# Local attention: one negated maximum, the exponential's bias for half of the heads, the token split as a stage of its own, and merged output operations

## The chip, the cores and the metric

The program runs on one core of one Trainium2 chip. The metric is the device time of one execution in microseconds (us), from the first to the last instruction and what lies around them. Times are medians of several executions. TensorE runs the matmuls, VectorE (DVE), ScalarE (ACT) and GpSimd (POOL) the rest, SyncE (SP) issues the transfers.

## The reference, cut to what matters

There are 32 sequences of 128 tokens with 128 features. A cross-attention with 16 heads of 8 features comes first, with a layer norm on either side, and then two layers of local attention with a gated feed-forward network. In these layers (8 heads of 64 features, window 64, so that a sequence of 128 tokens is one banded 128 x 128 score matrix per head):

```python
h = shift_token(x)                       # half of the features moved by one token
q, k, v = split(h @ wqkv)                # 3 x 512 columns
q, k = l2norm(q) * qs, l2norm(k) * ksc
q, k = rotary_xpos(q, k)
sim = where(mask, -max, (q * 8.0) @ k.T) # QK_SCALE = 8
o = softmax(sim) @ v
x = x + o @ wo
h = layernorm(shift_token(x)) * lg + lb
a, g = split(h @ w1 + b1)
x = x + (a * gelu(g)) @ w2 + b2
```

## The kernel before, in words

The work unit is one sequence: a tile with its 128 tokens on the partitions. All engines run the same outer loop `for t in range(END)` with END = 171. In every step each engine runs the stages of the cross-attention (`step_x`), and of local attention (`step_l`) and feed-forward (`step_f`) of either layer, whose tile `t - lag` exists. So a step works on several tiles, each in another stage. Layer 0 of local attention starts at step 35, when the cross-attention still has five steps to go, the feed-forward of layer 0 at step 66, with the last tile of local attention's first stage, and layer 1 at steps 102 and 133.

Local attention has five stages, one step apart: L_PROJ (tokens transposed, split into a high and a low part, and multiplied by the weights of q and k), L_ROT (rotary, norms, and v), L_SCORE (q and k transposed, scores, softmax numerator), L_WEIGH (probabilities transposed, times v, normalised) and L_OUT (transposed, output matmul, residual). Inside a step the order on each engine is written out by hand, and every instruction waits on semaphores for what it reads and for the buffers that it overwrites. An engine takes its instructions strictly in that order.

The order in a full step of local attention:
- PE (lines 600 to 620): `qk_T` (L531, 8 transposes), `prob_T(0)` (L560), `tokens_T` (L483), `prob_T(1)`, `o_T` (L582), `scores` (L542 the band mask, L547), `project_qk` (L488 to L490), `weigh(0)`, `weigh(1)` (L572), `project_out` (L596), `project_v` (L488 again).
- ACT (837 to 854): `qk_T` (L821, the copy out of PSUM), `tokens_T` (L772, L773), `prob_T(0)`, `prob_T(1)` (L782), `o_T` (L835), `high_part` (L790), `raw_qk` (L798), `square_qk` (L805), `exps(0)`, `exps(1)` (L829), `value` (L813).
- DVE (1165 to 1186): `squares` (L1093), `cosines` (L1083), `clamp` (L1101), `split_tokens` (L1069, L1073), `add_sines` (L1109), `maxima(0)`, `maxima(1)` (L1127), `subtract(0)`, `subtract(1)` (L1136), `unit_norm` (L1118), `inv_sums` twice (L1145), `o_norm` twice (L1153), `residual` (L1163).
- POOL: `rotary` (L1344, two halves) and `inv_norm` (L1353).

`project_qk` of a tile waits for `high_part` and `split_tokens` of the same tile, which wait for its `tokens_T`: three engines within the same step. `qk_T` on PE waits for `unit_norm`; `scores` for ACT's copy of `qk_T`; `raw_qk` for `project_qk`; `rotary` for `raw_qk`; `squares` for `square_qk`; `inv_norm` for `clamp`; `unit_norm` for `inv_norm`. The scores of the eight heads lie in two PSUM banks of four heads; the softmax takes each bank's maxima, subtracts them on DVE and exponentiates in SBUF with the factor 8 as the activation's scale.

Of the kernel before, what the change touches and what calls it, by code (L numbers as in the profile page):

```python
# [30 lines left out]
L_OFFSET = 3  # L31
L_AFTER_F = 4
# [3 lines left out]
def build(nc, ins, out):  # L36
# [12 lines left out]
    SCALE_L = 8.0  # L49
# [24 lines left out]
    FB_SHIFT, FB_T, FB_UP, FB_DOWN = 4, 5, ((0, 1), (2, 7)), 3  # L74
# [6 lines left out]
    for _ in range(LAYERS):  # L81
        L_AT.append(at)
        F_AT.append(at + NS - 1)
        at = F_AT[-1] + NS + L_AFTER_F
# [3 lines left out]
    with ExitStack() as ctx:  # L88
# [3 lines left out]
        def signal(name, per=1):  # L92
# [115 lines left out]
        l_s, l_max, l_sub, l_exp, l_pt, l_ptc, l_pv, l_rsum, l_o = (  # L208
            signal(n, HL // CH) for n in ("l_s", "l_max", "l_sub", "l_exp", "l_pt", "l_ptc", "l_pv", "l_rsum", "l_o"))
# [16 lines left out]
        def bc(ap, shape):  # L226
            return ap.to_broadcast(shape)

# [96 lines left out]
        def _(eng):  # L325
# [143 lines left out]
            def step_l(layer, t):  # L469
                active = within(t)  # L470

                def tokens_T():
                    s = t - L_PROJ
# [4 lines left out]
                    if layer == 0 and s == 0:  # L478
                        eng.wait_ge(x_topc.sem, after(x_topc, NS - 1))
                        eng.wait_ge(x_v.sem, after(x_v, NS - 2))  # L480
                    if layer == 0 and s == 1:
                        eng.wait_ge(x_v.sem, after(x_v, NS - 1))
                    eng.transpose(ps[:, LB_HT, 0:128], y_all[:, s, :], ident[:, :]).then_inc(l_ht.sem, 1)  # L483
# [8 lines left out]
                def project_qk():  # L492
# [32 lines left out]
                def qk_T():  # L525
# [26 lines left out]
                def prob_T(c):  # L552
                    s = t - L_WEIGH
                    g = layer * NS + s
                    eng.wait_ge(l_exp.sem, after(l_exp, g, c + 1))
                    eng.wait_ge(l_o.sem, after(l_o, g - 1, c + 1))
                    if layer == 0 and s == 0:
                        eng.wait_ge(x_res.sem, after(x_res, NS - 1))
                    for h in range(c * CH, (c + 1) * CH):
# [4 lines left out]
                def weigh(c):  # L564
                    s = t - L_WEIGH
                    g = layer * NS + s
                    eng.wait_ge(l_ptc.sem, after(l_ptc, g, c + 1))
                    if c == 0:
# [33 lines left out]
                if active(L_WEIGH):  # L602
                    prob_T(0)
                if active(L_PROJ):
                    tokens_T()
                if active(L_WEIGH):
                    prob_T(1)
# [6 lines left out]
                if active(L_WEIGH):  # L614
                    weigh(0)
                    weigh(1)
# [5 lines left out]
            def step_f(layer, t):  # L622
# [20 lines left out]
                def expand():  # L643
# [4 lines left out]
                    if s == 0:  # L648
                        eng.wait_ge(wf_in, (layer + 1) * (16 * N_WF_IN))
                        eng.wait_ge(l_sub.sem, after(l_sub, g + NS - 1))  # L650
                    if s == 1:
# [40 lines left out]
        def _(eng):  # L692
            begin(eng, x_ht, x_kr, x_v, x_topc, x_exp, l_htc, l_hi, l_raw, l_sq, l_v, l_qktc, l_exp, l_ptc, l_otc,
# [66 lines left out]
            def step_l(layer, t):  # L760
                active = within(t)

                def tokens_T():

                    s = t - L_PROJ
# [6 lines left out]
                    eng.activation(hTl[0:H, b, :], ps[0:H, LB_HT, 0:128], ACT.Copy).then_inc(l_htc.sem, 1)  # L772
                    eng.activation(hTl[H:D, b, 1:128], ps[H:D, LB_HT, 0:127], ACT.Copy).then_inc(l_htc.sem, 1)  # L773

                def prob_T(c):
                    s = t - L_WEIGH
                    g = layer * NS + s
                    eng.wait_ge(l_pt.sem, after(l_pt, g, c + 1))
                    eng.wait_ge(l_pv.sem, after(l_pv, g - 1, c + 1))
# [5 lines left out]
                def high_part():  # L785
                    s = t - L_PROJ
# [52 lines left out]
                if active(L_PROJ):  # L839
                    tokens_T()  # L840
                if active(L_WEIGH):
                    prob_T(0)
                    prob_T(1)
                if active(L_OUT):
                    o_T()
                if active(L_PROJ):
# [55 lines left out]
        def _(eng):  # L902
# [157 lines left out]
            def step_l(layer, t):  # L1060
                active = within(t)

                def split_tokens():
                    s = t - L_PROJ
# [58 lines left out]
                def maxima(c):  # L1123
                    s = t - L_SCORE
                    g, b = layer * NS + s, s % 2
                    eng.wait_ge(l_s.sem, after(l_s, g, c + 1))
                    eng.tensor_reduce(top[:, b, c * CH:(c + 1) * CH],  # L1127
                                      ps[:, LB_S + c, :].rearrange("p (h k) -> p h k", k=128), AX.X, ALU.max)\
                       .then_inc(l_max.sem, 1)

                def subtract(c):
                    s = t - L_SCORE
                    g, b = layer * NS + s, s % 2
                    eng.wait_ge(l_max.sem, after(l_max, g, c + 1))
                    eng.wait_ge(l_pt.sem, after(l_pt, g - 2, c + 1))
                    eng.tensor_tensor(prob[:, b, c * CH:(c + 1) * CH, :],  # L1136
                                      ps[:, LB_S + c, :].rearrange("p (h k) -> p h k", k=128),
# [314 lines left out]
```

## Time and profile before

| | us |
|---|---|
| median of 3 runs | 1039.98 (1038.76 to 1045.75) |
| the profiled execution: its own time | 1039.04 |
| its span, first to last instruction | 1037.3 |
| busy in the span: PE, DVE, ACT, POOL | 957.3, 887.9, 639.5, 567.8 |

Profiled times are from one execution. A row of the timeline gives the start from the span's first instruction, the duration, the engine, the line of the kernel, the operation with what it writes and reads, a count where equal neighbours were merged, and in brackets the idle time of the engine before it and what ended it. A row of a group gives count, busy time, mean duration of one, and the idle time before them.

### The profile page before, as it was taken

How to read it: one execution, taken by the hardware profiler on the slowest of the kernel's cores; microseconds unless marked ns; L12 is line 12 of the kernel's file. 1: busy time of each engine (PE TensorE's matmuls, PEld its weight loads, DVE VectorE, ACT ScalarE, POOL GpSimd, SP SyncE). 2: the span in 40 equal slices, each digit the busy share in tenths (PEclk: the TensorE clock that was granted, in tenths of full speed). 3: DMA queues.
4: the chain of work that ended last, by engine and by line, in shares of the span. 5: the costliest groups of instructions: out<-in, count | busy, mean ns of one | idle time of the engine just before them, and what ended most of it. 6: DMA issues, size and time to landing. Idle time of an engine off the chain costs nothing.

```text
span 1037.3 us, 32761 instructions
## 1 busy us (share of the span) xinstructions
PE 957.3 (92%) x12390; PEld 834.7 (80%) x12390; DVE 887.9 (86%) x2021; ACT 639.5 (62%) x1291; POOL 567.8 (55%) x616
## 2 busy tenths in 40 slices
PE   4999999999969999999999899789999999998998
PEld 3888889888747777777777799667777777777998
DVE  3688888888589999999999677699999999997775
ACT  2344444444447777777777666477777777775664
POOL 2444444444257766666667333376766666664553
PEclk9999999999989999999999999899999999999999
DMA  7100100000000000000000000000000000000011
GB/s 215 47 3 3 33 8 3 3 3 3 3 2 1 2 3 1 2 2 2 2 2 2 12 2 2 21 1 2 2 2 2 2 2 3 1 2 1 22 33 32
DMA packets 17754, 12.60 MB, mean 12 GB/s; under 512 B 4884, under 2 KB 16064, under 8 KB 17600
## 3 DMA queue, kind: packets, MB, share of 16 engines
q1 hardware_dynamic: 17600, 10.50, 3.7%
q8 instruction: 102, 1.67, 0.7%
q14 instruction: 52, 0.43, 0.1%
HBM read 8.40 MB, written 2.10 MB: 10 GB/s over the span
## 4 chain that ended last, share of the span: by engine, by line
PE 37%; POOL 37%; issue 21%; DVE 3%; ACT 1%; SPq 1%; DMA 0%; POOLq 0%; DVEq 0%
POOL t L1344 19%; POOL rn L1353 18%; PE ps L656 7%; PE ps L397 5%; PE ps L446 5%; PE ps L352 4%; PE ps L343 4%; PE ps L671 4%; PE ps L394 2%; PE ps L633 1%; PE ps L641 1%; PE ps L416 1%; PE ps L422 1%; DVE top L967 0%; PE ps L596 0%
## 5 line engine op out<-in xcount | busy, mean ns | idle before, releaser
L1344 POOL TENSOR_TENSOR t<-raw,tab 128x512 f32<-128x512 f32 x128 | 195.6, 1548 | 99.8 <-ACT raw L798 89.7
L1353 POOL TENSOR_TENSOR rn<-ssc,nhalf 128x16 f32<-128x16 f32 x64 | 187.8, 2934 | 82.0 <-DVE ssc L1101 81.9
L710 ACT ACTIVATE probX<-ps 128x1024 f32<-128x1024 f32 x64 | 65.5, 1024 | 123.2 <-PE ps L352 123.2
L798 ACT ACTIVATE raw<-ps 128x1024 f32<-128x1024 f32 x64 | 65.6, 1024 | 116.4 <-PE ps L490 116.4
L488 PE MATMUL ps<-wr,hr 128*128 128x512 f32 x192 | 87.1, 454 | 39.7 <-issue 25.8
L656 PE MATMUL ps<-hTf,w 128*128 128x128 f32 (+1 forms) x768 | 98.6, 278 | 0.0
L1223 DVE SCALAR_TENSOR_TENSOR hid<-ps,b,gate 128x128 f32<-128x128 f32 (+1 forms) x192 | 58.6, 342 | 41.7 <-PE ps L656 38.9
L352 PE MATMUL ps<-qT,kT 32*128 32x128 f32 x1024 | 91.9, 296 | 0.0
L1374 POOL TENSOR_TENSOR rstd<-ve,nhalf 128x1 f32<-128x1 f32 x64 | 36.1, 565 | 100.8 <-DVE ve L1203 100.8
L656 PEld LDWEIGHTS ps<-hTf,w 128*128 128x128 f32 (+1 forms) x768 | 88.1, 179 | 0.0
L1288 POOL TENSOR_TENSOR kT<-kraw,tabx 128x512 f32<-128x512 f32 x32 | 40.5, 1267 | 86.5 <-ACT kraw L718 86.5
L1127 DVE TENSOR_REDUCE top<-ps 128x4 f32<-128x512 f32 x128 | 82.0, 682 | 6.1 <-PE ps L547 6.0
L1083 DVE TENSOR_TENSOR t<-raw,tab 128x1024 f32<-128x1024 f32 x64 | 86.5, 1352 | 0.0
L967 DVE TENSOR_REDUCE top<-ps 128x8 f32<-128x1024 f32 x64 | 77.2, 1206 | 10.1 <-PE ps L343 10.1
L547 PEld LDWEIGHTS ps<-kT 64*128 64x128 f32 x1024 | 62.1, 187 | 27.1 <-issue 27.1
L572 PEld LDWEIGHTS ps<-vl,probX 128*64 128x64 f32 x2048 | 65.6, 139 | 22.0 <-issue 21.1
L1118 DVE TENSOR_TENSOR rot<-t,rn 128x1024 f32<-128x1024 f32 x64 | 79.8, 1247 | 3.4 <-issue 3.4
L1136 DVE TENSOR_TENSOR qT<-ps,top 128x512 f32<-128x512 f32 x128 | 81.8, 681 | 0.0
L488 PEld LDWEIGHTS ps<-wr,hr 128*128 128x128 f32 x192 | 37.1, 193 | 53.4 <-issue 33.9
L821 ACT ACTIVATE kT<-ps 128x1024 f32<-128x1024 f32 x64 | 65.7, 1027 | 23.0 <-PE ps L531 23.0
L829 ACT ACTIVATE qT<-qT 128x512 f32<-128x512 f32 x128 | 74.0, 633 | 9.0 <-DVE qT L1136 9.0
L1093 DVE TENSOR_REDUCE ss<-sq 128x16 f32<-128x1024 f32 x64 | 77.4, 1209 | 2.2 <-ACT sq L805 2.2
(134 smaller groups left out, 2753.0 us busy)
## 6 DMA issues: line engine op xcount, KB each, us to landing
out_dram<-x_all SPq DMA_DIRECT2D x8, 256.0 KB, 2.3
wqkv<-L_ffn_wqkv_dram SPq DMA_DIRECT2D x2, 768.0 KB, 7.1
w<-L_ffn_w_dram SPq DMA_DIRECT2D x2, 341.0 KB
x_all<-x_dram SPq DMA_DIRECT2D x1, 512.0 KB, 5.5
y_all<-ctx_dram SPq DMA_DIRECT2D x1, 512.0 KB, 6.7
wol<-L_ffn_wo_dram SPq DMA_DIRECT2D x2, 256.0 KB, 4.4
x_all<-x_dram SPq DMA_DIRECT2D x1, 256.0 KB, 3.5
y_all<-ctx_dram SPq DMA_DIRECT2D x1, 256.0 KB, 4.0
```

What stands on the lines that cost most here:

```text
L352: return eng.matmul(ps[:, j, n * 128:(n + 1) * 128], kT[r, b, n, :], qT[r, b, n, :], start=False, stop=True)
L488: eng.matmul(dst, hr[:, b, 0, :], wr[:, 0, w], start=True, stop=False)
L656: mm = eng.matmul(ps[0:rows(j), FB_UP[b][half], j * 128:(j + 1) * 128], w1[:, lo:lo + rows(j)], hTf[:, b, :], start=True, stop=True)
L829: eng.activation(p, p, ACT.Exp, scale=SCALE_L).then_inc(l_exp.sem, 1)
L967: eng.tensor_reduce(top[:, s % 2, 8 * half:8 * half + 8], ps[:, 2 * half:2 * half + 2, :].rearrange("p a (n k) -> p (a n) k", k=128), AX.X ...
L1083: eng.tensor_tensor(t1[:, b, :, :].rearrange("p a (h d) -> p a h d", d=DL), raw[:, b, :, :].rearrange("p a (h d) -> p a h d", d=DL), bc(ta ...
L1093: eng.tensor_reduce(ss[:, b, :], sq[:, :].rearrange("p (h d) -> p h d", d=DL), AX.X, ALU.add)\
L1118: eng.tensor_tensor(rot[:, b, :].rearrange("p (h d) -> p h d", d=DL), t1[:, b, :, :].rearrange("p a (h d) -> p (a h) d", d=DL), bc(rn[:, b ...
L1127: eng.tensor_reduce(top[:, b, c * CH:(c + 1) * CH], ps[:, LB_S + c, :].rearrange("p (h k) -> p h k", k=128), AX.X, ALU.max)\
L1136: eng.tensor_tensor(prob[:, b, c * CH:(c + 1) * CH, :], ps[:, LB_S + c, :].rearrange("p (h k) -> p h k", k=128), bc(top[:, b, c * CH:(c + ...
L1344: eng.tensor_tensor(w[:, :, :, dst], r[:, :, :, src], bc(tab[:, 1:4:2, dst].unsqueeze(2), [128, 2, HL, H2]), ALU.mult)\
L1353: eng.tensor_tensor(rn[:, b, :], ssc[:, b, :], nhalf[:, :], ALU.pow).then_inc(l_rn.sem, 1)
```

## The change

- Token transposition, split and high part form a stage L_HT, one step ahead of L_PROJ. Local attention starts one step earlier and the other stages stay at the steps where they were (END is 171 again). The transposed tokens move to PSUM bank 2 (bank 4 for the first two tiles), the probabilities to banks 6 and 7.
- The maxima of all eight heads come from one instruction that writes them negated. DVE adds them to four heads; for the other four ACT reads the scores from PSUM and takes the negated maximum as the exponential's bias, one instruction a head. The factor 8 moves from the exponential into the rotary table of q.
- ACT runs the biased exponentials between `raw_qk` and `square_qk`, and the other exponential after `square_qk`. PE and ACT take the second bank's probabilities first.
- `inv_sums` and `o_norm` are one instruction each, over both banks.
- On DVE `clamp` stands right behind `squares`, and `split_tokens` behind `add_sines`.

```diff
-L_OFFSET = 3
-L_AFTER_F = 4
+L_OFFSET = 2
+L_AFTER_F = 3
...
-    L_PROJ, L_ROT, L_SCORE, L_WEIGH, L_OUT = range(5)
+    L_HT, L_PROJ, L_ROT, L_SCORE, L_WEIGH, L_OUT = range(6)
...
-    LB_HT, LB_QK, LB_V, LB_S, LB_P = 6, 4, 3, 0, (2, 7)
+    LB_HT, LB_QK, LB_V, LB_S, LB_P = 2, 4, 3, 0, (6, 7)
...
                     if s == 0:
                         eng.wait_ge(w_split, (layer + 1) * 2)
                         if layer == 0:
+                            eng.wait_ge(l_htc.sem, after(l_htc, 1))
...
                     eng.wait_ge(l_sub.sem, after(l_sub, g - 1))
+                    eng.wait_ge(l_exp1.sem, after(l_exp1, g - 1))
...
-                def exps(c):
+                def exps_biased():
                     s = t - L_SCORE
                     g, b = layer * NS + s, s % 2
-                    eng.wait_ge(l_sub.sem, after(l_sub, g, c + 1))
-                    p = prob[:, b, c * CH:(c + 1) * CH, :].rearrange("p a b -> p (a b)")
-                    eng.activation(p, p, ACT.Exp, scale=SCALE_L).then_inc(l_exp.sem, 1)
+                    eng.wait_ge(l_max.sem, after(l_max, g))
+                    eng.wait_ge(l_pt.sem, after(l_pt, g - 2))
+                    for i in range(CH):
+                        h = CH + i
+                        eng.activation(prob[:, b, h, :], ps[:, LB_S + 1, i * 128:(i + 1) * 128], ACT.Exp,
+                                       bias=top[:, b, h:h + 1]).then_inc(l_exp1.sem, 1)
+
+                def exps():
...
+                    eng.wait_ge(l_sub.sem, after(l_sub, g))
+                    p = prob[:, b, 0:CH, :].rearrange("p a b -> p (a b)")
+                    eng.activation(p, p, ACT.Exp).then_inc(l_exp0.sem, 1)
...
                 if active(L_OUT):
                     o_T()
+                if active(L_HT):
+                    high_part()
                 if active(L_PROJ):
-                    high_part()
                     raw_qk()
+                if active(L_SCORE):
+                    exps_biased()
+                if active(L_PROJ):
                     square_qk()
                 if active(L_SCORE):
-                    exps(0)
-                    exps(1)
+                    exps()
...
+                    eng.tensor_reduce(top[:, b, 0:HL], ps[:, LB_S:LB_S + 2, :].rearrange("p c (h k) -> p (c h) k", k=128),
+                                      AX.X, ALU.max, negate=True).then_inc(l_max.sem, 1)
...
+                    eng.tensor_tensor(prob[:, b, 0:CH, :], ps[:, LB_S, :].rearrange("p (h k) -> p h k", k=128),
+                                      bc(top[:, b, 0:CH].unsqueeze(2), [128, CH, 128]), ALU.add).then_inc(l_sub.sem, 1)
...
                 if active(L_ROT):
                     squares()
+                    clamp()
                     cosines()
-                    clamp()
-                if active(L_PROJ):
+                    add_sines()
+                if active(L_HT):
                     split_tokens()
-                if active(L_ROT):
-                    add_sines()
                 if active(L_SCORE):
-                    maxima(0)
-                    maxima(1)
-                    subtract(0)
-                    subtract(1)
+                    maxima()
+                    subtract()
                 if active(L_ROT):
                     unit_norm()
                 if active(L_WEIGH):
-                    inv_sums(0)
-                    inv_sums(1)
-                    o_norm(0)
-                    o_norm(1)
+                    inv_sums()
+                    o_norm()
...
-    ropel = np.stack([cos * scale, sin * scale, cos / scale, sin / scale], axis=1)
+    ropel = np.stack([8 * cos * scale, 8 * sin * scale, cos / scale, sin / scale], axis=1)
```

## Rows read from the trace of the kernel before

**Rows 1.** The page, busy time, share of the span and instructions of each engine.

```profile
PE 957.3 (92%) x12390; PEld 834.7 (80%) x12390; DVE 887.9 (86%) x2021; ACT 639.5 (62%) x1291; POOL 567.8 (55%) x616
```

**Rows 2.** Groups by line and form: busy us, mean ns, idle before and releasers.

```profile
L488 PE MATMUL ps<-wr,hr 128*128 128x512 f32 x192 | 87.1, 454 | 39.7 <-issue 25.8 <-DVE hr L1073 9.2 <-ACT hr L790 4.6
```

**Rows 3.** Timeline of one full step of layer 0, PE and ACT.

```profile
492.74 1.03 ACT L821 ACTIVATE kT<-ps 128x1024 f32<-128x1024 f32 x1 [0.28 <-PE ps L531]
...
493.96 0.59 PE L542 MATMUL ps<-bandm,identb 128*128 128x512 bf16 x2
...
494.48 1.16 PE L547 MATMUL ps<-kT 64*128 64x128 f32 x16
...
495.68 0.32 ACT L790 ACTIVATE hr<-hhi 128x128 fp32r<-128x128 f32 x1
...
496.11 0.47 PE L488 MATMUL ps<-wr,hr 128*128 128x512 f32 x1 [0.46 <-issue]
...
497.77 1.03 ACT L798 ACTIVATE raw<-ps 128x1024 f32<-128x1024 f32 x1 [1.76 <-PE ps L490]
...
498.69 1.02 ACT L805 ACTIVATE sq<-ps 128x1024 f32<-128x1024 f32 x1
...
499.59 1.15 ACT L829 ACTIVATE qT<-qT 128x512 f32<-128x512 f32 x2
...
501.51 1.03 ACT L821 ACTIVATE kT<-ps 128x1024 f32<-128x1024 f32 x1 [0.28 <-PE ps L531]
```

**Rows 4.** Timeline of the same step, DVE and POOL.

```profile
494.09 0.16 DVE L1101 TENSOR_SCALAR ssc<-ss 128x16 f32<-128x16 f32 x1
...
494.25 0.23 DVE L1069 TENSOR_SCALAR hhi<-hTl 128x128 int32<-128x128 int32 x1
...
494.51 0.29 DVE L1073 TENSOR_TENSOR hr<-hTl,hhi 128x128 fp32r<-128x128 f32 x1
...
495.85 1.28 DVE L1127 TENSOR_REDUCE top<-ps 128x4 f32<-128x512 f32 x2
...
497.05 1.28 DVE L1136 TENSOR_TENSOR qT<-ps,top 128x512 f32<-128x512 f32 x2
...
498.24 1.22 DVE L1118 TENSOR_TENSOR rot<-t,rn 128x1024 f32<-128x1024 f32 x1
...
498.87 2.97 POOL L1344 TENSOR_TENSOR t<-raw,tab 128x512 f32<-128x512 f32 x2 [1.65 <-ACT raw L798]
499.38 0.24 DVE L1145 RECIPROCAL rsum<-ps 128x4 f32<-128x4 f32 x2
499.59 0.76 DVE L1153 TENSOR_TENSOR o_sb<-ps,rsum 128x256 f32<-128x256 f32 x2
...
500.26 0.28 DVE L1163 TENSOR_TENSOR y_all<-ps,y_all 128x128 f32<-128x128 f32 x1
...
501.58 1.34 DVE L1083 TENSOR_TENSOR t<-raw,tab 128x1024 f32<-128x1024 f32 x1
```

**Rows 5.** Timeline of PE in a last step of layer 0, without projection.

```profile
564.54 1.16 PE L547 MATMUL ps<-kT 64*128 64x128 f32 x16
...
565.63 1.15 PE L572 MATMUL ps<-vl,probX 128*64 128x65 f32 x32
```

**Rows 6.** Timeline of ACT in the feed-forward, its activations with a bias operand.

```profile
587.04 0.87 ACT L882 ACTIVATE gate<-ps,b 128x128 f32<-128x128 f32 x3
587.81 0.45 ACT L873 ACTIVATE hTf<-ps,lgb 128x128 f32<-128x128 f32 x1
```

**Rows 7.** Groups by line and form: the feed-forward's gate activation, whole span.

```profile
L882 ACT ACTIVATE gate<-ps,b 128x128 f32<-128x128 f32 x128 | 40.0, 364 | 19.8 <-PE ps L656 19.7
```

**Rows 8.** Timeline of an early step of layer 1: POOL, DVE and PE.

```profile
679.19 3.49 POOL L1344 TENSOR_TENSOR t<-raw,tab 128x512 f32<-128x512 f32 x2 [0.76 <-ACT raw L798]
679.35 2.18 DVE L1118 TENSOR_TENSOR rot<-t,rn 128x1024 f32<-128x1024 f32 x1
...
681.58 1.09 PE L531 MATMUL ps<-ident,rot 128*128 128x128 f32 x8 [2.84 <-DVE rot L1118]
```

More of the change, by code:

```diff
@@ L227, in bc, with ht_bank @@
             return ap.to_broadcast(shape)
+        def ht_bank(g):
+            return LB_QK if g < 2 else LB_HT
         def within(t):
@@ L478, in tokens_T @@
                     if layer == 0 and s == 0:
[L479 to L483, printed above, removed]
+                        eng.wait_ge(x_q.sem, after(x_q, NS - 1))
+                    if layer == 0 and s == 2:
+                        eng.wait_ge(x_exp.sem, after(x_exp, NS - 1, 1))
+                    eng.transpose(ps[:, ht_bank(g), 0:128], y_all[:, s, :], ident[:, :]).then_inc(l_ht.sem, 1)
                 def project(dst, b, c):
@@ L554, in prob_T @@
                     g = layer * NS + s
-                    eng.wait_ge(l_exp.sem, after(l_exp, g, c + 1))
-                    eng.wait_ge(l_o.sem, after(l_o, g - 1, c + 1))
+                    if c == 0:
+                        eng.wait_ge(l_exp0.sem, after(l_exp0, g))
+                    else:
+                        eng.wait_ge(l_exp1.sem, after(l_exp1, g))
+                    eng.wait_ge(l_o.sem, after(l_o, g - 1))
                     if layer == 0 and s == 0:
                         eng.wait_ge(x_res.sem, after(x_res, NS - 1))
+                        eng.wait_ge(x_v.sem, after(x_v, NS - 1))
                     for h in range(c * CH, (c + 1) * CH):
@@ L566, in weigh @@
                     g = layer * NS + s
-                    eng.wait_ge(l_ptc.sem, after(l_ptc, g, c + 1))
-                    if c == 0:
+                    eng.wait_ge(l_ptc.sem, after(l_ptc, g, 2 - c))
+                    if c == 1:
                         eng.wait_ge(l_v.sem, after(l_v, g))
@@ L650, in expand @@
                         eng.wait_ge(l_sub.sem, after(l_sub, g + NS - 1))
+                        eng.wait_ge(l_exp1.sem, after(l_exp1, g + NS - 1))
                     if s == 1:
@@ L771, in tokens_T @@
                     H = D // 2
-                    eng.activation(hTl[0:H, b, :], ps[0:H, LB_HT, 0:128], ACT.Copy).then_inc(l_htc.sem, 1)
-                    eng.activation(hTl[H:D, b, 1:128], ps[H:D, LB_HT, 0:127], ACT.Copy).then_inc(l_htc.sem, 1)
+                    eng.activation(hTl[0:H, b, :], ps[0:H, ht_bank(g), 0:128], ACT.Copy).then_inc(l_htc.sem, 1)
+                    eng.activation(hTl[H:D, b, 1:128], ps[H:D, ht_bank(g), 0:127], ACT.Copy).then_inc(l_htc.sem, 1)
                 def prob_T(c):
@@ L777, in prob_T @@
                     g = layer * NS + s
-                    eng.wait_ge(l_pt.sem, after(l_pt, g, c + 1))
-                    eng.wait_ge(l_pv.sem, after(l_pv, g - 1, c + 1))
+                    eng.wait_ge(l_pt.sem, after(l_pt, g, 2 - c))
+                    eng.wait_ge(l_pv.sem, after(l_pv, g - 1, 2 - c))
                     if layer == 0 and s == 0:
@@ L1121, in unit_norm, with maxima @@
                        .then_inc(l_rot.sem, 1)
-                def maxima(c):
+                def maxima():
                     s = t - L_SCORE
                     g, b = layer * NS + s, s % 2
[L1126 to L1131, printed above, removed]
+                    eng.wait_ge(l_s.sem, after(l_s, g))
+                    eng.wait_ge(l_exp1.sem, after(l_exp1, g - 2))
+                    eng.tensor_reduce(top[:, b, 0:HL], ps[:, LB_S:LB_S + 2, :].rearrange("p c (h k) -> p (c h) k", k=128),
+                                      AX.X, ALU.max, negate=True).then_inc(l_max.sem, 1)
@@ L1141, in inv_sums, with out_halves @@
-                def inv_sums(c):
+                    eng.wait_ge(l_max.sem, after(l_max, g))
+                    eng.wait_ge(l_pt.sem, after(l_pt, g - 2))
+                    eng.tensor_tensor(prob[:, b, 0:CH, :], ps[:, LB_S, :].rearrange("p (h k) -> p h k", k=128),
+                                      bc(top[:, b, 0:CH].unsqueeze(2), [128, CH, 128]), ALU.add).then_inc(l_sub.sem, 1)
+                def out_halves():
+                    return ps[:, LB_P[0]:LB_P[1] + 1, 0:CH * (DL + 1)]\
+                        .rearrange("p c (h d) -> p c h d", d=DL + 1)
```

58 lines of the change are left out of this document (27 added, 31 removed).

## Prediction

> **What bounds the kernel now.** I read the page's busy shares first: PE is busy for 92% of the span and DVE for 86% [rows 1]. Both shares are means over unlike stages, so the second view was the timeline of one full step of local attention, engine by engine [rows 3, 4]. ACT's copy of the transposed q and k comes at 492.74 and again at 501.51: a step is 8.77 us. DVE fills it almost without a gap, but look at 494.09: `clamp` lasts 0.16, an independent successor starts about 0.08 before its predecessor's end (495.85 + 1.28 against 497.05), so the split could start at 494.17 and starts at 494.25. DVE waits 0.08; it follows someone else. PE's one wait is ahead of `project_qk`: ACT's `high_part` ends at 496.00, the matmul starts at 496.11. The scores start at 494.48, 1.63 earlier; in a last step, which has no projection, the next group follows the scores after 1.09 [rows 5]. So PE waits 1.63 - 1.09 = 0.54 in each full step for a chain that runs through the same step: copy of q and k, token copies, probability copies, output copy, high part, all in ACT's order. Third, the groups [rows 2]: 25.8 us of such waits of 0.46 are 56 full steps, 28 a layer. They hold the expected gain. Another 9.2 and 4.6 us, waited for DVE's and ACT's part of the split, are the first steps of the layers.
>
> **The change part by part.**
>
> *Token split one step ahead.* `project_qk` then finds its operands from the step before. PE's step becomes 8.77 - 0.54 = 8.23. Nothing is added: one transposition, three ACT and two DVE instructions a tile stand elsewhere in the lists; no transfer moves, and neither SP's nor POOL's queue is touched. The first `project_qk` gains a wait for the token copies of tile 1, with all of PE's list behind it; the copies follow their transposition directly, so I charge 0.5 us once. The first split runs beside other work, the cross-attention in layer 0 and the feed-forward's end in layer 1.
>
> *DVE.* From 8.77: the wait goes (-0.08). One of two subtractions goes, half of 497.05 to 498.24 (-0.60). The two maxima take 1.20 from start to start; one over 128x1024 should take what `unit_norm` takes on as many elements, 1.22 [rows 4]. But the subtraction now needs the result of the instruction just before it. Such a pair starts 0.03 after the end (494.25 + 0.23, then 494.51) instead of 0.08 before it, so 1.25 (+0.05; between 0 and +0.2). Reciprocal and normalisation take 0.88 from 499.38 to 500.26; merged they save two starts and gain one dependence: -0.09 (0 to -0.2). Two more pairs become dependent, `squares` with `clamp` and `cosines` with `add_sines` (+0.22). `cosines` took 1.34 rather than 1.22 because it started at 501.58 while POOL's rotary ran until 501.84; behind `clamp` it starts later (-0.12). Sum -0.62: DVE needs 8.15.
>
> *ACT.* One exponential goes: half of 1.15 less the overlap of 0.11 (497.77 + 1.03 against 498.69) is 0.52 [rows 3]. Four biased ones come. No row shows them. The nearest is the gate, also 128x128 from PSUM with a bias operand: three take 0.87, one 0.364, so they follow each other after (0.87 - 0.364) / 2 = 0.253 [rows 6, 7], and four take 1.01. The upper bound is the neighbour with two operands, 0.45 each and no overlap, 1.80; the lower is the same 1.01. I take 1.01, since function form, shape and operand agree. ACT is no bound by its sum, but it is in a loop with PE: from ACT's copy to the start of the scores 1.74, scores to `project_qk` 1.09, to the start of `raw_qk` 1.66 (497.77 - 496.11), and on ACT from `raw_qk` to the next copy 3.74, less the idle 0.28 and 0.11 of overlap that then comes, 3.35; now + 1.01 - 0.52 = 3.84. Loop: 8.33. PE answers ACT within 0.11 (496.00 to 496.11) while the mask follows the copy by 0.19, so up to 0.08 of this is slack: 8.25 to 8.33.
>
> Here the Trainium skill speaks against the change: by "ScalarE: Activation LUTs", section "What ACT_TABLE_LOAD costs", an activation with a per-partition bias takes about (N + 335) / 1.2 ns and neighbours overlap by about 93 ns. That is an estimate of 293 ns each and 1.17 for four; by it the loop would be 8.49 and the time about 1015. The gate's row is 0.364 and its spacing 0.253, below the page's figure, and the row decides.
>
> So PE 8.23, ACT with PE 8.25 to 8.33, DVE 8.15: I take 8.30. The gain is 0.47 x 56 = 26.3 us. What is late next is ACT, by less than 0.1 ahead of PE and DVE.
>
> *Waits added.* `qk_T` on PE waits for the biased exponentials of the tile before: these end about 0.9 after the end of `raw_qk`, `qk_T` comes about 1.6 after it. The biased exponentials wait for the maxima, which end a subtraction ahead of `unit_norm`, some 0.8 before ACT is there. If that cover went, `square_qk` and all behind it would slip with them.
>
> *First and last steps.* The 9.2 + 4.6 = 13.8 us of PE's waits for the split go, but in these steps `unit_norm` is late next; it waits for POOL's inverse norm, which waits for `clamp`, now about 1.2 earlier. I take 5 us of 13.8, bounds 0 and 13.8. In the two last steps of each layer the biased exponentials start before the subtraction has ended: 1.5 us in all (0 to 4). Feed-forward and cross-attention keep their times.
>
> Sum: 26.3 + 5 + 1.5 - 0.5 = 32.3. From the profiled execution's 1039.04 (span 1037.3) that gives 1006.7; the median lies 0.9 above that execution, so I say 1007.
>
> **The rivals.**
>
> *A blocked `unit_norm` (slower).* At 679.19 POOL's rotary started, at 679.35 `unit_norm`: it lasted 2.18 instead of 1.22, and rotary 3.49 instead of 2.97 [rows 8, 4]. At 498.24 `unit_norm` came 0.63 before rotary, and kept its 1.22. Who starts first keeps the other out. After the change rotary starts 0.07 after the end of `raw_qk`. `squares` cannot start before `square_qk` has ended, at 1.92 after it (1.01 + 1.02 - 0.11). `unit_norm` to the next `squares` is about 2.13, so `unit_norm` stands 8.15 - 2.13 = 6.02 behind `squares`, at 7.94, while the next rotary starts at 8.37: 0.43 of margin, against 0.63 now. Should DVE slip by that, the step would be: `unit_norm` ends 2.34 after rotary's start, `qk_T` follows by 0.05 and lasts 1.09 [rows 8], copy after 0.05, 4.49 to `raw_qk`, 1.03, and 0.07 to the next rotary: 9.12. At +0.35 in 56 steps and -6 at the edges that is 1053. For it: DVE (8.15) and the rest (8.30) are close, so a little more on DVE moves `unit_norm` later in every step until it is caught. Against: as long as DVE is the faster it waits at `squares`, and the margin is kept. Before the change early steps were caught and later ones not.
> The Trainium skill, "SBUF — State Buffer", section "Who interferes with whom", has this as a rule: a DVE instruction with two SBUF inputs contends with POOL's reads, and issue order decides who blocks. The trace agrees (2.18 against 1.22).
>
> *ACT becomes the bound.* Without overlap four biased exponentials cost 4 x 0.364 = 1.46, the loop 8.70 to 8.78, and only the edges gain: about 1031. For it: the loop is the longest already. Against: gates overlap.
>
> *The merged instructions save little.* If each of the four dependent pairs costs 0.15 more, DVE takes 8.75 and only the edges gain: about 1034. Against: the pair in the rows shows 0.11 in all [rows 4].
>
> **How the numbers follow.** Forecast (8.2 to 8.4 a step): 0.66, with a range of its own from 995 to 1016; ACT the bound, wholly or in part, 1011 to 1033: 0.16; blocked `unit_norm` in most steps, about 1053: 0.10; DVE without gain, about 1034: 0.05; better than all bounds: 0.03. The lower end, 995, is 8.23 a step (30.2) with all 13.8 at the start; the upper, 1034, takes in ACT without overlap. About 1% (10.4 us) is what a measurement tells from no change. Below 1029.6 lie the forecast, the better case and most of ACT's: 0.82; within 1%: 0.08; slower: 0.10.
>
> **What would show it.** Right: full steps of 8.2 to 8.4 between two copies of q and k; PE without its idle 0.46 ahead of `project_qk`; four biased exponentials within 1.1; one reduction of about 1.2; `unit_norm` at 1.22 in nearly all steps and ahead of rotary; `cosines` at 1.22. Wrong: `unit_norm` of 2.2 in many steps, ACT without idle time and steps above 8.5, or PE waiting for the transposed q and k.

## The result, and the profile after

| | before | after |
|---|---|---|
| median, us | 1040.80 (4 runs, 1038.76 to 1045.75) | 1013.47 (4 runs, 1012.51 to 1036.61) |
| the profiled execution: time, span | 1039.04, 1037.3 | 1012.51, 1009.7 |
| a full step of local attention | 8.77 | 8.27 |

The ratio is 0.9728, interval 0.9683 to 0.9772: faster by 2.7%. The forecast was 1007, its own range 995 to 1016. The run of 1036.61 stands outside the ratio; it belongs to this kernel, and the experiments come back to it.

The page of the changed kernel, busy time (as [rows 1]):

```profile
PE 941.7 (93%) x12268; PEld 832.4 (82%) x12390; DVE 848.1 (84%) x1765; ACT 670.7 (66%) x1483; POOL 633.0 (63%) x616
```

Rows of the timeline of a full step; they answer to [rows 3, 4]:

```profile
484.06 1.07 ACT L830 ACTIVATE kT<-ps 128x1024 f32<-128x1024 f32 x1
...
484.59 1.22 DVE L1105 TENSOR_TENSOR t<-raw,tab 128x1024 f32<-128x1024 f32 x1
...
484.75 3.81 POOL L1370 TENSOR_TENSOR rn<-ssc,nhalf 128x16 f32<-128x16 f32 x1
...
486.82 0.50 PE L490 MATMUL ps<-wr,hr 128*128 128x512 f32 x1
...
487.45 1.22 DVE L1150 TENSOR_REDUCE top<-ps 128x8 f32<-128x1024 f32 x1
...
488.70 0.69 DVE L1158 TENSOR_TENSOR qT<-ps,top 128x512 f32<-128x512 f32 x1
489.30 1.22 DVE L1140 TENSOR_TENSOR rot<-t,rn 128x1024 f32<-128x1024 f32 x1
489.43 1.14 ACT L840 ACTIVATE qT<-ps,top 128x128 f32<-128x128 f32 x4
...
489.61 3.30 POOL L1361 TENSOR_TENSOR t<-raw,tab 128x512 f32<-128x512 f32 x2 [1.04 <-ACT raw L807]
...
490.43 1.06 ACT L814 ACTIVATE sq<-ps 128x1024 f32<-128x1024 f32 x1
...
492.33 1.07 ACT L830 ACTIVATE kT<-ps 128x1024 f32<-128x1024 f32 x1
```

Busy time in this step, from copy to copy, of PE, PE's weight loads, DVE, ACT and POOL (then granted clock, DMA share, GB/s), and the group that answers to [rows 2]:

```profile
484.06:492.33 8.27, 8.22 (x89) 6.88 (x89) 8.10 (x13) 7.17 (x16) 7.11 (x4) 1.00 0.01 3
```
```profile
L490 PE MATMUL ps<-wr,hr 128*128 128x512 f32 x192 | 87.4, 455 | 2.3 <-ACT sq L814 1.3 <-ACT hTl L782 1.0
```

PE is busy for 8.22 of 8.27: its wait of 0.46 ahead of `project_qk` is gone (39.7 of idle time became 2.3). DVE is busy for 8.10. Two things to keep in mind: `unit_norm` (489.30) starts only 0.31 ahead of POOL's rotary (489.61), and POOL's `rn` takes 3.81.

Where the 27.6 us of span came from is read from ACT's copies of q and k. Tiles 3 and 30 of layer 0, before:

```profile
326.18 1.03 ACT L821 ACTIVATE kT<-ps 128x1024 f32<-128x1024 f32 x1 [0.28 <-PE ps L531]
...
562.91 1.03 ACT L821 ACTIVATE kT<-ps 128x1024 f32<-128x1024 f32 x1 [0.28 <-PE ps L531]
```

and after:

```profile
326.79 1.07 ACT L830 ACTIVATE kT<-ps 128x1024 f32<-128x1024 f32 x1
...
550.25 1.07 ACT L830 ACTIVATE kT<-ps 128x1024 f32<-128x1024 f32 x1
```

These 27 steps took 236.73 and take 223.46: 13.27 less. In layer 1 they gain 13.16. Full steps therefore give 26.4. The span's start up to tile 3 of layer 0 loses 0.6, the stretch from tile 30 of layer 0 to tile 3 of layer 1 gains 0.8, the end 1.0.

### The profile page after: what moved, and what is told of

The parts are those of the page before. It is cut to its first block, busy times and chain, and to the rows that moved or that the text cites. A ratio compares the mean times of both kernels' runs of the same rounds, so it can differ in the third digit from the quotient of the medians.

```text
span 1009.7 us, 32643 instructions
## 1 busy us (share of the span) xinstructions
PE 941.7 (93%) x12268; PEld 832.4 (82%) x12390; DVE 848.1 (84%) x1765; ACT 670.7 (66%) x1483; POOL 633.0 (63%) x616
## 4 chain that ended last, share of the span: by engine, by line
PE 83%; issue 7%; DVE 4%; POOL 2%; ACT 2%; SPq 1%; DMA 0%; DVEq 0%; POOLq 0%; ACTq 0%
PE ps L665 8%; PE ps L551 7%; PE ps L400 6%; PE ps L604 6%; PE ps L580 6%; PE ps L535 5%; PE ps L449 5%; PE ps L568 5%; PE ps L490 5%; PE ps L355 4%; PE ps L680 4%; PE ps L346 4%; PE ps L492 4%; PE ps L491 4%; PE ps L590 3%
## 5 line engine op out<-in xcount | busy, mean ns | idle before, releaser
L1370 POOL TENSOR_TENSOR rn<-ssc,nhalf 128x16 f32<-128x16 f32 x64 | 243.0, 3796 | 16.7 <-DVE ssc L1123 10.0
L1361 POOL TENSOR_TENSOR t<-raw,tab 128x512 f32<-128x512 f32 x128 | 207.2, 1640 | 72.5 <-ACT raw L807 63.8
L551 PEld LDWEIGHTS ps<-kT 64*128 64x128 f32 x1024 | 62.9, 189 | 27.6 <-issue 27.6
L989 DVE TENSOR_REDUCE top<-ps 128x8 f32<-128x1024 f32 x64 | 77.1, 1205 | 10.0 <-PE ps L346 10.0
L1150 DVE TENSOR_REDUCE top<-ps 128x8 f32<-128x1024 f32 x64 | 77.9, 1218 | 8.3 <-PE ps L551 8.3
L535 PE MATMUL ps<-ident,rot 128*128 128x128 f32 x512 | 69.1, 280 | 13.6 <-DVE rot L1140 10.3
L1131 DVE TENSOR_TENSOR t<-t 128x1024 f32<-128x1024 f32 x64 | 78.4, 1225 | 3.4 <-POOL t L1361 1.2
L535 PEld LDWEIGHTS ps<-ident,rot 128*128 128x128 f32 x512 | 61.3, 144 | 23.6 <-DVE rot L1140 12.3
L346 PE MATMUL ps<-kT,qT 32*128 32x128 f32 x1024 | 74.2, 283 | 4.5 <-DVE qT L997 2.6
L355 PEld LDWEIGHTS ps<-qT,kT 32*128 32x128 f32 x1024 | 77.3, 187 | 1.0
```

The source lines that it names most:

```text
L346: return eng.matmul(ps[:, j, n * 128:(n + 1) * 128], qT[r, b, n, :], kT[r, b, n, :], start=True, stop=True)
L355: return eng.matmul(ps[:, j, n * 128:(n + 1) * 128], kT[r, b, n, :], qT[r, b, n, :], start=False, stop=True)
L551: mm = eng.matmul(ps[:, LB_S + c, i * 128:(i + 1) * 128], q, k, start=False, stop=True, skip_group_check=True)
L1131: eng.tensor_tensor(both, both, t2[:, b, :, :].rearrange("p a b -> p (a b)"), ALU.add)\
L1361: eng.tensor_tensor(w[:, :, :, dst], r[:, :, :, src], bc(tab[:, 1:4:2, dst].unsqueeze(2), [128, 2, HL, H2]), ALU.mult)\
L1370: eng.tensor_tensor(rn[:, b, :], ssc[:, b, :], nhalf[:, :], ALU.pow).then_inc(l_rn.sem, 1)
```

## The experiments

**The two halves of the change.** The stage alone:

```diff
-    L_PROJ, L_ROT, L_SCORE, L_WEIGH, L_OUT = range(5)
+    L_HT, L_PROJ, L_ROT, L_SCORE, L_WEIGH, L_OUT = range(6)
...
-                if active(L_PROJ):
+                if active(L_HT):
                     split_tokens()
```

> The kernel before with the token split moved a stage ahead (and the PSUM banks that this needs), nothing else. My theory: PE's 0.54 us a step goes, so PE and ACT could go at 8.25, but DVE still needs 8.69 (8.77 less its wait of 0.08). DVE is then the slower one, unit_norm moves back against the end of raw_qk in every step, until POOL's rotary starts first and shuts it out (2.2 us instead of 1.22); then a step is rotary's start to unit_norm's end 2.34 and 6.8 for the transposed q and k round to the next rotary, 9.1 to 9.2. So not faster at all: slower than before by some 10 to 25 us (1050 to 1065). Rival A, the stage is the whole gain and DVE hides: steps of 8.28, about 1013. Rival B, DVE bounds but nothing is shut out: steps of 8.69, about 1036, and unit_norm at 1.22 throughout.

Measured: 1064.97, ratio 1.0238 [1.0216, 1.0261], steps of 9.18. POOL's rotary and `unit_norm` in one step of it:

```profile
488.45 3.49 POOL L1349 TENSOR_TENSOR t<-raw,tab 128x512 f32<-128x512 f32 x2 [0.42 <-ACT raw L802]
488.95 1.86 DVE L1123 TENSOR_TENSOR rot<-t,rn 128x1024 f32<-128x1024 f32 x1
```

Rotary is 0.50 ahead, and `unit_norm` lasts 1.86. The theory holds: removing PE's wait brings rotary forward, and DVE, still with all its work, comes too late.

The other half alone, with the split back in the projection's step and ahead of `add_sines`:

```diff
-    L_HT, L_PROJ, L_ROT, L_SCORE, L_WEIGH, L_OUT = range(6)
+    L_PROJ, L_ROT, L_SCORE, L_WEIGH, L_OUT = range(5)
+    L_HT = L_PROJ
...
-                if active(L_HT):
-                    split_tokens()
```

> The changed kernel with the token split back in the projection's own step (behind cosines on DVE, as before the change): one negated maximum, four biased exponentials, merged output operations, clamp behind squares stay. My theory: PE again waits about 0.5 for the high part, and the biased exponentials lengthen the loop of ACT with PE: steps of 8.8 to 8.9 with DVE idle for half a microsecond in each, 1040 to 1050, no gain although DVE's work shrinks by 0.6 a step. unit_norm stays at 1.22. Rival, DVE was the bound before and its shorter list is the gain: steps of 8.3, about 1013.

Measured: 1042.34, ratio 1.0019 [1.0010, 1.0029], steps of 8.86. PE's wait is back, as the group shows:

```profile
L494 PE MATMUL ps<-wr,hr 128*128 128x512 f32 x192 | 86.6, 451 | 44.7 <-issue 30.3 <-DVE hr L1098 9.7 <-ACT hr L802 4.6
```

So one half costs 25, the other about 2, and both together gain 27. Neither number could be added to the other.

**The order on DVE.** `clamp` behind `cosines`, as it was:

```diff
-                    clamp()
                     cosines()
+                    clamp()
```

> The changed kernel with clamp behind cosines, as before the change; squares, cosines, clamp, add_sines, split follow. My theory: the inverse norm on POOL then starts some 1.2 us later and is not held up by cosines but by add_sines (its 2.9 stays 3.8 or so), cosines starts earlier and runs into rotary; unit_norm comes too late for its place ahead of rotary, is shut out (2.2 us), and steps go to 9.1 to 9.6: 1060 to 1085. Rival, the place of clamp only matters for the dependent pair: DVE gets 0.1 shorter, PE still bounds, steps of 8.28 and about 1013, or a few us less at the start of the layers because the inverse norm takes 2.9 instead of 3.8.

Measured: 1092.50, ratio 1.0507 [1.0489, 1.0525], steps of 9.64. The group of `unit_norm`:

```profile
L1140 DVE TENSOR_TENSOR rot<-t,rn 128x1024 f32<-128x1024 f32 x64 | 135.0, 2109 | 37.2 <-POOL rn L1370 37.2
```

The mechanism is as expected, the price higher (the range was 1060 to 1085): `unit_norm` is shut out in nearly all steps, and also waits 37.2 for `rn`, behind which rotary follows on POOL at once, 0.12 ahead of it.

`unit_norm` behind the output's normalisation:

```diff
-                if active(L_ROT):
-                    unit_norm()
                 if active(L_WEIGH):
                     inv_sums()
                     o_norm()
+                if active(L_ROT):
+                    unit_norm()
```

> The changed kernel with unit_norm behind inv_sums and o_norm on DVE, some 0.8 us later, the sum of DVE's work unchanged. My theory: this takes more than the margin of unit_norm ahead of rotary, so rotary starts first, unit_norm takes about 2.2, and the transposed q and k wait for it: steps of 9.1 to 9.2, 1060 to 1065. Rival, order on DVE is free as long as its sum is below PE's 8.28 (unit_norm has 0.7 us of slack against the transposition that reads it): 1013 to 1018.

Measured: 1067.84, ratio 1.0267 [1.0247, 1.0287], steps of 9.18: the theory's step, with the time 3 above its range. But `unit_norm` lasts 1.52 here and not 2.2, since it starts 0.84 behind rotary. This holds throughout: in 288 cases, over all the traces, `unit_norm` starts 0.03 to 0.95 behind rotary, and it ends 2.33 to 2.38 after rotary's start in every one. It gets in behind the first of rotary's two halves, and the second half waits for it (they take 1.28 and 2.25 at 479.16 in the execution of 1037.98, shown below), so in this range the price of coming late does not depend on how late.

**The order on ACT.**

```diff
                     raw_qk()
+                    square_qk()
                 if active(L_SCORE):
                     exps_biased()
-                if active(L_PROJ):
-                    square_qk()
```

> The changed kernel with square_qk ahead of the biased exponentials on ACT. Theory (the order carries weight: qk_T on PE waits for the biased exponentials of the tile before): in the changed kernel these start at 481.16 and square_qk at 482.16 for 1.06, so behind the square they would end about 1.06 later, at 483.3, while qk_T starts at about 482.95; the step grows by about 0.35 to 0.4, to 8.6 to 8.7, the time to 1031 to 1037, and PE's qk_T waits for ACT's exponentials. Rival A (the order does not matter, as squares on DVE comes earlier by the same 1.06): 8.28 a step, 1013. Rival B (squares earlier lets DVE run ahead, unit_norm gains margin, nothing else is late): below 1013, at most by 5.

Measured: two groups of runs, four from 1041.21 to 1042.79 and six from 1052.21 to 1054.87; ratio over all 1.0087 [1.0048, 1.0127]. The profiled execution is of the lower group, with steps of 8.75:

```profile
490.91 1.02 ACT L814 ACTIVATE sq<-ps 128x1024 f32<-128x1024 f32 x1
...
491.81 1.15 ACT L840 ACTIVATE qT<-ps,top 128x128 f32<-128x128 f32 x4
...
493.11 1.06 PE L535 MATMUL ps<-ident,rot 128*128 128x128 f32 x8 [0.29 <-ACT qT L840]
```

PE's `qk_T` waits for the biased exponentials, as the theory says, but the step grows by 0.48, not by 0.35 to 0.4. The upper group would be one layer in steps of 9.2 (27 x 0.45 = 12.2); no execution of it was profiled, so this is not shown. If it is so, the lead of 0.79 that `unit_norm` has in the profiled execution does not rule a slow layer out.

**All eight heads by DVE.**

```diff
-                    eng.tensor_tensor(prob[:, b, 0:CH, :], ps[:, LB_S, :]...
+                    eng.tensor_tensor(prob[:, b, 0:HL, :], ps[:, LB_S:LB_S + 2, :]...
...
-                    for i in range(CH):
-                        h = CH + i
-                        eng.activation(prob[:, b, h, :], ...
+                    p = prob[:, b, CH:HL, :].rearrange("p a b -> p (a b)")
+                    eng.activation(p, p, ACT.Exp).then_inc(l_exp1.sem, CH)
```

> The changed kernel with all eight heads subtracted by DVE in one instruction and one exponential over 128x1024 behind square_qk; no biased exponentials. Theory: DVE gets 0.55 to 0.6 more a step, and unit_norm, which starts only about 0.3 ahead of POOL's rotary in the changed kernel, is then caught by it in every step: unit_norm of 1.7 to 2.2, steps of 9.1 to 9.2, 1058 to 1066, slower than the kernel before. Rival A (no lock, DVE alone is the bound): 8.27 + 0.55 = 8.8 a step, 1040 to 1045. Rival B (the split into halves is worth nothing, the stage did it all): 8.3 a step, 1013.

Measured: 1070.77, ratio 1.0289 [1.0261, 1.0317], steps of 9.22, `unit_norm` at 1.68 in nearly every step. The mechanism is the theory's; the time lies 5 above its upper end. The expectation spoke of one exponential over 128x1024; the kernel has two over 128x512, both behind `square_qk`, which the edit moves forward. Against this kernel the halving is worth 57 us. How much of it is DVE's shorter list and how much the lead over rotary was not separated: by the expectation's 8.8 a step without a block, which no run shows, the block would be 0.42 x 56 = 24 us, an estimate.

**A wait that makes a kernel faster.** The kernel with the stage alone, and in POOL's rotary:

```diff
                     eng.wait_ge(l_add.sem, after(l_add, g - 2))
+                    eng.wait_ge(l_rot.sem, after(l_rot, g - 1))
```

> The kernel with the stage alone (1064.97, 9.18 a step), with one wait more: POOL's rotary waits for unit_norm of the tile before, so that it cannot start ahead of it. Theory (who starts first keeps the other out): unit_norm is back at 1.22 in every step, and an added wait makes the kernel faster: 8.8 to 9.0 a step, 1043 to 1055. Rival (unit_norm lasts longer for another reason, or the pair merely shares a port, so that order does not matter): no gain, 1064 or more, as rotary and all behind it start later.

Measured: 1055.33, ratio 1.0146 [1.0123, 1.0169], steps of 8.97: 9.6 less than without the wait, at the end of the theory's range. The groups of `unit_norm` and `cosines`:

```profile
L1088 DVE TENSOR_TENSOR t<-raw,tab 128x1024 f32<-128x1024 f32 x64 | 103.9, 1623 | 0.0
...
L1123 DVE TENSOR_TENSOR rot<-t,rn 128x1024 f32<-128x1024 f32 x64 | 77.8, 1216 | 5.1 <-issue 5.1
```

`unit_norm` is back at 1.22 (it was 1.77 in the mean). The later rotary now meets `cosines`, which pays with 1.62: the contention is moved, not removed. That the order of the two decides which is held up is shown: a wait that only delays rotary shortened `unit_norm` and the step.

**A second rhythm.** `unit_norm` between the maxima and the subtraction:

```diff
                     maxima()
+                if active(L_ROT):
+                    unit_norm()
+                if active(L_SCORE):
                     subtract()
-                if active(L_ROT):
-                    unit_norm()
```

> The changed kernel with unit_norm on DVE between the maxima and the subtraction, 0.66 earlier. Theory (PE and the loop of PE and ACT set the step, DVE has some time over; unit_norm's place matters only against POOL's rotary): steps stay at 8.25 to 8.3, unit_norm leads rotary by 0.9 instead of 0.3 and is shut out in fewer of the first steps; 1009 to 1014. Rival A (unit_norm sets the step through qk_T): 0.3 or more less a step, below 1000. Rival B (the subtraction, 1.22 later, holds up the unbiased exponential, the transposes of the probabilities or PE's next qk_T): above 1020.

Measured: 1014.45 (1012.60 to 1016.10), ratio 0.9751 [0.9726, 0.9776], steps of 8.27, the changed kernel's time. `unit_norm` now leads by 0.97:

```profile
488.81 1.22 DVE L1140 TENSOR_TENSOR rot<-t,rn 128x1024 f32<-128x1024 f32 x1
...
489.78 2.64 POOL L1362 TENSOR_TENSOR t<-raw,tab 128x512 f32<-128x512 f32 x2 [1.05 <-ACT raw L807]
```

That it would be shut out in fewer of the first steps did not come true: in either kernel these are tile 2 of layer 0 (2.22, in the changed kernel 1.61) and tile 0 of layer 1 (2.00).

Then one delay, in one tile of 64, in the changed kernel and in this one:

```diff
+                    if g == 10:
+                        eng.tensor_reduce(junk[:, :], sq[:, 0:512]..., AX.X, ALU.add)
                     eng.tensor_reduce(ss[:, b, :], ...
```

> The changed kernel with one extra reduction on DVE (0.68 us), once, ahead of squares of tile 10 of layer 0; its result is used by nothing. unit_norm of this tile then starts about 0.3 behind POOL's rotary instead of 0.3 ahead. Theory (the lock holds itself: unit_norm caught once lets PE and ACT start late, DVE stays behind rotary): the steps after it stay at 9.1 to 9.2 to the layer's end, 20 steps of 0.85, so 1028 to 1032 from a delay of 0.7; the one run of the changed kernel that took 1036.61, 23.5 above its others, would be the same with all of one layer. Rival (the lock dissolves, as it does after the first steps of each layer): unit_norm at 2 for one to three tiles, then 8.28 again, 1014 to 1017.

> The same single delay of 0.68 us in the kernel whose unit_norm stands between the maxima and the subtraction. Theory (what decides is the distance between unit_norm and rotary, here 0.9): unit_norm still starts about 0.3 ahead of rotary, keeps its 1.22, and nothing follows: 1013 to 1016. Rival (any delay on DVE upsets the order, wherever unit_norm stands): as much above 1014 as the other kernel with the delay.

Measured: 1031.84 (1030.83 to 1034.15), ratio 0.9925 [0.9903, 0.9947], for the changed kernel, and 1013.30 (1012.65 to 1015.29), ratio 0.9748 [0.9730, 0.9765], with `unit_norm` between. The changed kernel with the delay, rotary and `unit_norm`:

```profile
373.76 1.22 DVE L1143 TENSOR_TENSOR rot<-t,rn 128x1024 f32<-128x1024 f32 x1
374.07 3.29 POOL L1364 TENSOR_TENSOR t<-raw,tab 128x512 f32<-128x512 f32 x2 [1.05 <-ACT raw L808]
...
375.97 0.69 DVE L1117 TENSOR_REDUCE junk<-sq 128x8 f32<-128x512 f32 x1
...
382.34 3.50 POOL L1364 TENSOR_TENSOR t<-raw,tab 128x512 f32<-128x512 f32 x2 [0.46 <-ACT raw L808]
382.62 2.08 DVE L1143 TENSOR_TENSOR rot<-t,rn 128x1024 f32<-128x1024 f32 x1
```

and the other kernel, the same tile:

```profile
381.70 1.23 DVE L1143 TENSOR_TENSOR rot<-t,rn 128x1024 f32<-128x1024 f32 x1
382.07 3.25 POOL L1365 TENSOR_TENSOR t<-raw,tab 128x512 f32<-128x512 f32 x2 [0.46 <-ACT raw L808]
```

A delay of 0.69 costs the first kernel 18 us: the steps to the layer's end are 9.2, with rotary 0.14 to 0.17 ahead and `unit_norm` at 2.2. It costs the second nothing: `unit_norm` keeps 0.37 of its lead and wins it back over the next tiles (0.50, 0.59, 0.69, 0.79, 0.88, 0.96), about 0.1 a step. The changed kernel itself was run again:

> The changed kernel itself, more often. Theory (unit_norm 0.3 ahead of rotary can be caught in a run by the spread of its first steps): most runs at 1012 to 1014, some at 1020 to 1040, more than the kernel with unit_norm between shows. Rival (the run of 1036.61 was a disturbance that any kernel can meet): all runs at 1012 to 1014.

Measured: 1011.41, 1012.26, 1012.84, 1016.12 and 1037.98. The execution of 1037.98 was the profiled one: granted clock 0.99 as in the others, layer 0 in steps of 9.21 from tile 2 to tile 29, layer 1 in steps of 8.27. Two neighbouring steps of its layer 0:

```profile
479.16 3.50 POOL L1361 TENSOR_TENSOR t<-raw,tab 128x512 f32<-128x512 f32 x2 [0.59 <-ACT raw L807]
479.32 2.21 DVE L1140 TENSOR_TENSOR rot<-t,rn 128x1024 f32<-128x1024 f32 x1
...
481.58 1.09 PE L535 MATMUL ps<-ident,rot 128*128 128x128 f32 x8 [0.69 <-DVE rot L1140]
...
488.38 3.48 POOL L1361 TENSOR_TENSOR t<-raw,tab 128x512 f32<-128x512 f32 x2 [0.58 <-ACT raw L807]
488.53 2.19 DVE L1140 TENSOR_TENSOR rot<-t,rn 128x1024 f32<-128x1024 f32 x1
```

This tells why the rhythm holds. `unit_norm` ends at 481.53. From there the path through `qk_T`, copy, scores, projection and `raw_qk` reaches rotary after 6.85, DVE's own list reaches the next `unit_norm` after 7.00. Both start from the same event, and rotary wins by 0.15 each time. In the fast rhythm PE is still busy when `unit_norm` ends (at 482.25; `qk_T` follows at 482.91), so rotary's path takes 7.36, to 489.61, against DVE's 7.05, and DVE wins by 0.31. The earlier run of 1036.61 has the same size, but was not profiled; with it two of nine executions of the changed kernel were so slow. With `unit_norm` between it was none of four, and none of four with the delay. Eight runs alone would not prove it; the pair with the delay does show what the lead is worth. Whether the second kernel would hold the slow rhythm if a larger delay put it there was not tried.

The executions of 1012.51 and 1037.98, both of the changed kernel, part at `qk_T` of tile 2 of layer 0. That of 1012.51 comes first, each with the busy time of the stretch that follows (the 0.50 and 1.00 are the granted clock):

```profile
315.90 1.97 PE L535 MATMUL ps<-ident,rot 128*128 128x128 f32 x8 [2.60 <-DVE rot L1140]
315.90:318.50 2.60, 2.60 (x12) 2.60 (x13) 2.53 (x6) 1.39 (x3) 1.10 (x2) 0.50 0.00 0
...
315.78 1.09 PE L535 MATMUL ps<-ident,rot 128*128 128x128 f32 x8 [2.89 <-DVE rot L1140]
315.78:318.40 2.62, 2.57 (x22) 2.42 (x23) 2.55 (x6) 2.24 (x5) 1.12 (x2) 1.00 0.00 0
```

In the first PE goes through this stretch at the lower of its two levels, 1.2 GHz, and in the second at 2.4 GHz. With PE at 1.2 GHz the next rotary comes at 324.07, 0.79 behind `unit_norm`; with PE at 2.4 GHz it comes at 322.58, 0.33 ahead, and the layer is caught. The changed kernel with the delay, whose layer 0 starts in steps of 8.27, has 1.97 there too. These are three traces; no run set the clock, so this is read and not shown, and why it fell in two of them and not in the third, after waits of 2.60, 2.55 and 2.89, stays open.

**The first steps.** On top of `unit_norm` between: three edits there.

```diff
+                first = t == L_SCORE
+                if active(L_PROJ) and first:
+                    square_qk()
                 if active(L_SCORE):
                     exps_biased()
...
+                first = t == L_ROT
+                if active(L_HT) and first:
+                    split_tokens()
                 if active(L_ROT):
                     squares()
...
+                    if s in (1, 2):
+                        eng.wait_ge(l_rot.sem, after(l_rot, g - 1))
```

> The kernel with unit_norm between the maxima and the subtraction (1014.45), and three changes in the first steps of each layer: square_qk ahead of the biased exponentials in the first step that has them (the function table loads for 1.28 there in layer 1, and squares on DVE waits 3.47 for it), the token split ahead of squares in the first step that has both (ACT's raw_qk waits 3.88 for it), and rotary of tiles 1 and 2 waiting for unit_norm of the tile before (2.00 and 2.22 there). Theory (the first steps are a chain through squares, clamp, inverse norm and unit_norm, lengthened by these): 1006 to 1012, 3 to 8 less. Rival (each is hidden behind the chain of transposes, scores and projection at the slow start): no difference, 1012 to 1016.

Measured: 1016.77 (1016.01 to 1018.10), ratio 0.9779 [0.9763, 0.9796]. Neither theory: about 2 slower. POOL and DVE at the start of layer 1:

```profile
649.64 2.51 POOL L1370 TENSOR_TENSOR t<-raw,tab 128x512 f32<-128x512 f32 x2 [8.62 <-issue]
...
650.90 1.33 DVE L1094 TENSOR_SCALAR hhi<-hTl 128x128 int32<-128x128 int32 x1 [1.46 <-ACT hTl L782]
```

The split, put first, waits 1.46 for the token copies and is then itself shut out by rotary (1.33 instead of 0.22), with `squares` (at 652.48) and the whole chain behind it. The wait reached only one of its two targets: `unit_norm` of tile 0 of layer 1 takes 1.22 now, but tile 2 of layer 0 stays at 2.22, because the rotary that shuts it out is that of tile 3, which was given no wait. The three edits were not taken apart. The version to keep is the one with `unit_norm` between: within 0.2% of the changed kernel's median, and a delay of 0.69 does not tip it. Its place has an edge of its own: `unit_norm` starts only 0.09 behind the end of `rn`, and at 709.50 and 841.85 it starts 0.34 late, with no releaser in the profile; the lead falls to 0.61 and recovers.

## Why the prediction was right, and where it was not

*The full steps* were right, term by term. The idle 0.54 on PE went: 8.23 was forecast, 8.22 is busy. DVE: 8.15 forecast, 8.10 busy, and about 8.18 by the 0.1 a step at which a lost lead comes back; the negated maximum takes 1.22, the subtraction starts 0.03 after it, and `cosines` is back at 1.22. The four biased exponentials occupy ACT for 1.00 (489.43 to 490.43), forecast 1.01 from the gate's rows. The Trainium skill, "ScalarE: Activation LUTs", section "What ACT_TABLE_LOAD costs", would have given an estimated 1.17 with its overlap of about 93 ns; here four of 0.374 take 1.14, so neighbours overlap by more, about 0.12, and the row decides. The time of about 1015 that the Trainium skill's figure gave lies nearer to 1013.47 than the forecast, but by luck: the term that it raised is not where the forecast missed. The step of 8.30 was 8.27, the 26.3 us were 26.4. PE's list alone fills that step (8.22 of 8.27).

*The step that failed* is "I take 5 us of 13.8" for the first steps. PE no longer waits for the split there (2.3 in all), but instead of the 5 less 0.5 of the forecast the first steps lost 0.5, below the lower bound of 0: 0.6 lost in layer 0, 0.1 gained in layer 1 (0.8 less the 0.7 that the last step of layer 0 gained). The waits for the split were replaced by others as long. The text had `unit_norm` late next, which is so in layer 1. In layer 0 PE does not wait for it in the first step but for what is queued behind it on DVE. Before, layer 0's first projection:

```profile
289.83 0.77 PE L488 MATMUL ps<-wr,hr 128*128 128x512 f32 x1 [4.01 <-DVE hr L1073]
...
296.79 1.09 PE L531 MATMUL ps<-ident,rot 128*128 128x128 f32 x8
```

After, DVE, POOL and PE in the same step:

```profile
287.63 1.22 DVE L1105 TENSOR_TENSOR t<-raw,tab 128x1024 f32<-128x1024 f32 x1
...
291.71 1.23 DVE L1140 TENSOR_TENSOR rot<-t,rn 128x1024 f32<-128x1024 f32 x1 [1.13 <-POOL rn L1370]
292.86 0.28 DVE L1017 TENSOR_TENSOR x_all<-ps,x_all 128x128 f32<-128x128 f32 x1
```
```profile
287.78 3.85 POOL L1370 TENSOR_TENSOR rn<-ssc,nhalf 128x16 f32<-128x16 f32 x1 [1.78 <-DVE ssc L1123]
```
```profile
293.29 1.94 PE L449 MATMUL ps<-probX,vx 128*32 128x128 f32 x32 [5.71 <-DVE x_all L1017]
...
296.86 1.80 PE L535 MATMUL ps<-ident,rot 128*128 128x128 f32 x8
```

The wait of 4.01 became one of 5.71 for the cross-attention's residual, behind `unit_norm`, behind `rn`. `clamp` is earlier, but `cosines` now starts just before `rn` and keeps it out: 3.85 instead of the 2.91 that it took in the same step before. After this idle time PE is granted 0.66 from 290 to 300 us (0.76 before), a stretch at both of its levels, 1.2 and 2.4 GHz, and `qk_T` takes 1.80 instead of 1.09. So it starts where it did (296.79, 296.86) and ends later.

In layer 1 PE waited 1.30 and 4.63 for the split; now it waits 1.34 for `square_qk` and 5.69 for `unit_norm`, which waits for a `rn` of 3.82 and then starts behind rotary (2.00). In the first step that has exponentials PE waits for the biased ones, behind a load of the function table that stood behind `square_qk` before:

```profile
657.46 1.97 PE L535 MATMUL ps<-ident,rot 128*128 128x128 f32 x8 [5.69 <-DVE rot L1140]
...
666.27 1.28 ACT L840 ACT_TABLE_LOAD   x1
...
668.85 1.07 PE L535 MATMUL ps<-ident,rot 128*128 128x128 f32 x8 [2.96 <-ACT qT L840]
```

That the order on ACT is a price there is read from these rows and not shown: from the first copy of layer 1 to the second this trace takes 11.01, the other one of the changed kernel 12.62, and the two runs with `square_qk` first in this step 11.72 and 13.54.

*The last steps* (1.5) are as forecast: from tile 30's copy to tile 31's the layers took 7.93 and 7.98 and take 7.24 each, 1.4 less in all, and 7.24 also in the run with the softmax half alone.

*The rival of the blocked `unit_norm`* was worked out well and placed wrongly. Its step of 9.12 is 9.21, its 2.34 from rotary's start to the end of `unit_norm` is 2.36, the lead 0.31 for 0.43. But the text priced it for all 56 steps; it comes by layers, at 25 us a layer, in one profiled execution and by its size in one more of nine. Its reason against, that DVE as the faster engine keeps its lead, holds only until something takes the lead away once. The Trainium skill, "SBUF — State Buffer", section "Who interferes with whom", says that issue order decides who blocks; the added wait that took 9.6 us off a kernel agrees. *ACT as the bound* fell: the biased exponentials overlap. *The merged instructions save little* fell: DVE is busy for 8.10 in a step instead of 8.73.

## What to carry to other kernels

Where two engines exclude each other, look not at the shares but at the lead of the one that must come first, and put that instruction where a delay of one short instruction does not use it up: 0.7 us once cost 18. Being late has a fixed price here, 0.9 a step whether by 0.15 or 0.84, so shaving the lateness gains nothing until the order turns. Parts of a change that move such a lead can't be priced one by one: here +25 and +2 made -27. Where a wait at the edge of a stage goes, follow the next instruction on every engine, with its queue, before counting the gain.

## What was not expected of the hardware

- POOL's `rn` on 128x16 takes 2.90 or 3.81 (means 2934 and 3796 ns before and after), by whether DVE's `cosines` starts before it; 63 of 64 tiles of the changed kernel pay this. With `cosines` ahead of `clamp` it is `add_sines` that starts before it, and the mean is 3856. The price is hidden by POOL's idle time except in the first steps.
- A short DVE instruction with one SBUF input is held up too: the split's first part took 1.33 beside rotary instead of 0.22.
- One program on one core has two lasting rhythms, 8.27 and 9.21 a step, at the same granted clock (1.00 in 324 to 333 us of either execution); a single delay of 0.69 us moves it from one to the other until the layer's end.
- The lower clock came with the shorter layer: in the first steps a stretch at the granted clock of 0.50 went with a rotary 1.49 later, and `unit_norm` stayed ahead of it for the rest of the layer.
